# A transformer layer with routed experts on one core: attention scores from 16-bit parts, a row transpose given to the DMA, and a new order of work in the attention loop

## The chip, the core and the metric

The kernel runs on one core of a Trainium2 chip. A core has a matmul engine (TensorE, PE in the profile), a vector engine (VectorE, DVE), a scalar engine (ScalarE, ACT), GpSimd (POOL) and SyncE (SP), which here only issues DMAs. Each engine runs its own instructions in program order and waits for the others by semaphores. The metric is the device time of one execution in microseconds, less is better.

## What is computed

The reference, cut to what matters, for 4 batches of 1024 rows of 512 numbers:

```
def attention(n, ctx):                       # 16 heads of 32; 64 context rows per batch
    q, k, v = split(n @ Wq.T + bq), split(ctx @ Wk.T + bk), split(ctx @ Wv.T + bv)
    s = (q @ k.T * tau + delta) / sqrt(32)
    return merge(softmax(s) @ v) @ Wo.T + bo
def ffn(n):                                  # a shared expert, and the best 2 of 8 by a gate
    shared = silu(n @ sh_up_w + sh_up_b) @ sh_down_w + sh_down_b
    return shared + sum(weight[e] * (silu(n @ up_w[e] + up_b[e]) @ down_w[e] + down_b[e]) for e in top2)
x = x + attention(layernorm(x), ctx_1024)
x = x + ffn(layernorm(x))
```

All of it is fp32. The kernel gets near to fp32 with 16-bit matmuls: a number is kept as a high half (its f16) and a low half (the f16 of what is left), and a product is three matmuls, high by high, high by low and low by high (`PRODUCTS`, `split_products`, L441 to L446).

## The kernel before

The 4096 rows are 32 tiles of 128 rows (`TILES`), eight to a batch (`TB`). The program has a start, an attention loop over the tiles, a loop for the shared expert and the routing, and a loop over 39 slots of 256 rows for the chosen experts. No scheduler is at work: the order on each engine is the order in which its block is written.

**Start.** SP loads x of the first eight tiles, then the context and the weights. VectorE takes the layernorm of nine tiles in one batch, PE turns them and makes keys and values with fp32 matmuls, then projects the queries of the first half group, and the scores of tiles 0 and 1.

**Attention loop, iteration n.** PE turns the probabilities of tile n and the normed rows of tile n-2 (`n_turn`), multiplies the heads of tile n-1 by Wo (`project_o`), the probabilities of tile n by the values (L1455), projects queries for q = n+5 (`project_q`, one block of 128 features by 512 rows), turns the heads of tile n (`oturn`), runs the gate of tile n-2 and the scores of tile n+2. A tile's scores are four fp32 matmuls (L1320, each two records in the trace) and two short ones that add delta (L1322). ScalarE copies what PE turned out of PSUM (`pT`, `nT`, `oT`), takes the exponentials, the guesses of the square roots for the layernorms (`guess`, L573 and L575), the high halves of rows, and the high half of one chunk of expert weights (`early_weights`, L706, which signals `wst_hi`). VectorE takes the maximum and subtracts it (`max_sub`, L938 and L942), adds the projected heads to x (`add_rows`, L1057), divides and splits the heads (`norm_heads`, L1067 to L1077), norms rows for the gate (`norm_rows`, ends with L1085), takes the moments of an x tile ahead (`moments`, L1092 and L1094), makes the low half of the weight chunk (L1122, waits `wst_hi`) and norms the x tile ahead (`norm`, ends with L1102). GpSimd makes the other low halves and two additions of biases. SP loads x, stores the parts and rows, turns x by a transposing DMA (L419), and fills scratch rows with zeros.

The two waits around the weight chunk on VectorE and ScalarE, which the steps below follow, are these:

```
                    if m < TILES:
                        moments(m)
                    if n < TILES:
                        dve.wait_ge(wst_hi, n + 1)
```

**Shared expert and routing.** For each tile PE multiplies up and down; VectorE splits the hidden rows (L1243, L1245), adds x (L1260), and places the rows of all tiles for the chosen experts in small steps between (L1148 to L1235). GpSimd then scatters rows.

## Time and profile before

| | us |
|---|---|
| median of 3 runs | 1067.81 (1067.41 to 1067.93) |
| the profiled execution | 1065.62 |
| its span in the trace | 1063.9 |
| start and first tile, up to tile 2's maximum on VectorE | 86.89 |
| attention loop, from there to tile 31's maximum (29 tiles) | 330.28 |
| from there to the shared expert's steady run | 35.07 |
| shared expert and routing | 196.64 |
| chosen experts | 415.02 |

The page gives busy shares of 92% for PE, 55% for VectorE, 49% for ScalarE and 43% for GpSimd. A row of the timeline gives the start and the length of an instruction or a run of them, the engine, the line, what is written and read, and in brackets how long the engine sat idle before and what it waited for. Lengths overlap a little, since an instruction's end is drawn out while the next has begun; steps are therefore taken from start to start.

### The profile page before, as it was taken

To read this page: it belongs to the slowest core of one execution; us is meant where nothing else is said; L and a number is where in the kernel's file an instruction comes from. 1 tells how busy PE (TensorE), PEld (TensorE's weight loads), DVE (VectorE), ACT (ScalarE), POOL (GpSimd) and SP (SyncE) were. 2 spreads that over 40 slices of the span, in tenths; PEclk is the share of its full clock that TensorE was granted. 3 is DMA by queue.
4 is the path that set the end of the run, shared out by engine and by line. 5 is a ranking of instruction groups with operands and counts; after the bars stand their busy time and mean duration, and the time that the engine had idled before them with its cause. 6 is when DMAs were issued, how large, how long until landed. Compare 5 with 4: busy or idle time off the path is not lost.

```text
span 1063.9 us, 22992 instructions
## 1 busy us (share of the span) xinstructions
PE 982.2 (92%) x8378; PEld 649.1 (61%) x8378; DVE 584.7 (55%) x1089; ACT 516.8 (49%) x894; POOL 462.3 (43%) x382
## 2 busy tenths in 40 slices
PE   2989999999999997789998999999999999999994
PEld 2445555655555554666776776666666667676662
DVE  6928888888887777485443443333333333333331
ACT  2446787787777666573543542232222322232321
POOL 3235666665665555327864601223232323223232
PEclk9989999999999999899999999999999999999998
DMA  9706677677774223458999857666776666666654
GB/s 325 290 11 163 207 238 238 225 220 247 238 205 140 100 80 120 138 162 306 384 360 327 292 174 123 104 101 106 106 105 111 95 111 99 106 102 106 103 87 50
DMA packets 188655, 180.93 MB, mean 170 GB/s; under 512 B 125443, under 2 KB 125958, under 8 KB 188422
## 3 DMA queue, kind: packets, MB, share of 16 engines
q1 hardware_dynamic: 168928, 135.38, 43.6%
q0 software_dynamic: 17792, 42.74, 21.1%
q8 instruction: 73, 1.20, 0.5%
q10 hardware_dynamic: 1830, 1.36, 0.4%
q14 instruction: 32, 0.26, 0.1%
HBM read 61.30 MB, written 91.40 MB: 144 GB/s over the span
## 4 chain that ended last, share of the span: by engine, by line
PE 76%; DVE 13%; DMA 4%; ACT 3%; issue 2%; POOL 1%; SPq 0%; DVEq 0%; ACTq 0%
PE psum L446 61%; PE psum L438 6%; PE psum L1320 5%; DMA arena<-in_ffn_w 2%; PE psum L1322 2%; DVE small L1060 2%; DVE arena L1057 2%; DVE psum L1070 2%; DVE arena L1075 2%; DVE arena L1077 2%; PE psum L1356 1%; DMA arena<-in_x 1%; ACT arena L722 1%; DVE arena L972 1%; PE psum L1455 1%
## 5 line engine op out<-in xcount | busy, mean ns | idle before, releaser
L446 PE MATMUL psum<-arena 128*128 128x256 f16 (+3 forms) x5496 | 761.4, 299 | 10.8 <-ACT arena L681 5.2
L446 PEld LDWEIGHTS psum<-arena 128*128 128x128 f16 (+1 forms) x5496 | 472.8, 98 | 271.3 <-issue 8.5
L910 POOL DMA_INDIRECT out<-arena x78 | 121.0, 1551 | 322.9 <-DVE arena L1307 322.6
L438 PE MATMUL psum<-small,arena 128*128 128x128 f16 x1344 | 97.9, 224 | 47.8 <-POOL arena L809 19.4
L789 ACT ACTIVATE arena<-arena 128x512 f32 x78 | 56.2, 722 | 171.7 <-DVE arena L1307 171.7
L438 PEld LDWEIGHTS psum<-small,arena 128*128 128x128 f16 x1344 | 81.1, 100 | 69.5 <-issue 29.5
L1289 DVE CAST arena<-arena 128x512 f16<-128x512 f32 x78 | 33.3, 427 | 163.4 <-ACT arena L774 163.4
L774 ACT ACTIVATE arena<-psum,small 128x256 f32<-128x256 f32 x156 | 65.4, 470 | 114.6 <-PE psum L446 114.6
L1307 DVE SCALAR_TENSOR_TENSOR arena<-psum,arena 128x512 f32<-128x512 f32 x78 | 58.6, 751 | 95.3 <-PE psum L446 93.5
L814 POOL TENSOR_TENSOR arena<-arena 128x1024 f16<-128x1024 f32 x32 | 68.0, 2125 | 90.8 <-ACT arena L629 90.8
L839 POOL TENSOR_TENSOR arena<-arena 128x512 f16<-128x512 f32 x32 | 47.7, 1492 | 72.4 <-ACT arena L667 72.4
L889 POOL DMA_INDIRECT sorted_rows<-arena x64 | 67.1, 1048 | 18.6 <-issue 9.7
L1320 PE MATMUL psum<-arena 128*128 128x256 f32 x256 | 71.6, 402 | 1.0 <-ACT arena L623 0.9
L696 ACT ACTIVATE arena<-psum 128x2048 f16<-128x2048 f16 x32 | 59.9, 1873 | 9.2 <-PE psum L438 8.3
L681 ACT ACTIVATE arena<-psum 128x1024 f16<-128x1024 f16 x32 | 32.7, 1022 | 57.2 <-PE psum L438 57.2
L1291 DVE TENSOR_TENSOR arena<-arena 128x512 f16<-128x512 f32 x78 | 54.0, 693 | 2.7
L809 POOL TENSOR_TENSOR arena<-arena 128x512 f16<-128x512 f32 x32 | 38.0, 1187 | 38.6 <-ACT arena L612 38.6
L1243 DVE CAST arena<-arena 128x512 f16<-128x512 f32 x32 | 13.9, 434 | 72.0 <-ACT arena L689 71.9
L938 DVE TENSOR_REDUCE small<-psum 128x16 f32<-128x1024 f32 x32 | 39.0, 1218 | 22.5 <-PE psum L1322 22.5
L1320 PEld LDWEIGHTS psum<-arena 128*128 128x128 f32 x256 | 43.4, 189 | 12.5 <-issue 9.2
L1057 DVE SCALAR_TENSOR_TENSOR arena<-psum,arena 128x512 f32<-128x512 f32 x32 | 22.1, 692 | 46.9 <-PE psum L446 46.9
L842 POOL TENSOR_TENSOR arena<-arena 128x512 f32<-128x512 f32 x32 | 43.7, 1366 | 0.0
(152 smaller groups left out, 951.9 us busy)
## 6 DMA issues: line engine op xcount, KB each, us to landing
sorted_rows<-arena SPq DMA_DIRECT2D x26, 804.0 KB, 5.2
arena<-in_ffn_w SPq DMA_DIRECT2D x72, 256.0 KB, 4.1
xrows<-arena SPq DMA_DIRECT2D x32, 512.0 KB, 2.7
arena<-in_x SPq DMA_DIRECT2D x56, 256.0 KB, 4.0
arena<-xrows SPq DMA_DIRECT2D x32, 256.0 KB, 5.6
out<-arena SPq DMA_DIRECT2D x32, 256.0 KB, 4.3
x_parts<-arena SPq DMA_DIRECT2D x24, 256.0 KB, 4.4
arena<-xrows POOLq DMA_DIRECT2D x18, 256.0 KB, 6.3
```

Source lines behind the costliest of these rows:

```text
L438: last = eng.transpose(dst[:, h, k, :], src_hi_lo[:, h, k * P:(k + 1) * P], ident)
L446: last = eng.matmul(dst, lhs(a, k), rhs(c, k), start=(n == 0), stop=(n == 3 * KB - 1))
L696: act.activation(pT, probT_ps, ACT.Copy).then_inc(pT_ready, 1)
L774: ins = act.activation(shid[:, m, :], sup_ps[n % 2][:, a, i, :], ACT.Silu, bias=upb[:, bass.ds(place * KB + m, 1)], scale=1.0 / WSCALE)
L789: act.activation(wbias[:, u, :], downb[:, bass.ds(place, 1), :].rearrange("p o n -> p (o n)"), ACT.Copy, scale=slot_meta[:, n % NMETA, u, ...
L814: pool.tensor_tensor(phl[:, m % 2, LO, :], prob[:, m % 2, :], phl[:, m % 2, HI, :], ALU.subtract).then_inc(plo_done, 1)
L839: pool.tensor_tensor(hl[:, D:], xn2, hl[:, 0:D], ALU.subtract).then_inc(nlo_done, 1)
L889: pool.indirect_dma_start(out=sorted_rows[:, :], out_offset=bass.IndirectOffsetOnAxis(ap=row[:, ROW + k:ROW + k + 1].bitcast(U32), axis=0) ...
L910: pool.indirect_dma_start(out=out[:, :], out_offset=bass.IndirectOffsetOnAxis(ap=slot_meta[:, n % NMETA, u, 0:1].bitcast(U32), axis=0), in ...
L1291: dve.tensor_tensor(lo, hid_a, hi, ALU.subtract).then_inc(shid_split, 1)
L1307: dve.scalar_tensor_tensor(out=sout[:, n % 2, u, :], in0=sdown_ps[u], scalar=slot_meta[:, n % NMETA, u, bass.ds(E + place, 1)], in1=wbias[ ...
L1320: pe.matmul(bank[:, j * 256:(j + 1) * 256], qT[:, qi, g, col:col + P], kblk[:, b, g, :], start=(j == 0), stop=False, skip_group_check=True)
```

## The change

- Scores: keys and queries are kept as f16 halves, and a tile's scores are twelve f16 matmuls (L1380) and two for delta (L1383) in place of four in fp32. tau goes into the queries, so the queries' copy out of PSUM becomes two ScalarE instructions (`q_out`, L643 and L645) and a GpSimd subtraction (`q_lo`, L860); keys take five ScalarE instructions each in place of one.
- Queries are projected for q = n+6, x is normed three tiles ahead and not two, and the scores of tile n+2 are issued in two halves, one before and one after the turn of the heads.
- The normed rows are turned by a transposing DMA from `xrows` (L523) for all tiles but the last two. PE's `n_turn` and ScalarE's copy of it fall away there; the gate of tile n-4 runs in iteration n.
- On ScalarE the chunk's high half (L758) now stands behind the copy of the turned heads (L754). On VectorE the low half of the chunk stays where it was, between `moments` and `norm`.
- The bias of the shared expert is added by VectorE in the shared loop (one more 128x512 addition per tile) and no longer by GpSimd in the attention loop.
- Start: context and key weights are loaded first, keys and values come before the turns, layernorm is taken in two batches (four tiles, five tiles), six blocks of queries are projected before the loop in place of five, and the norms of tiles 9 and 10 stand before the first maximum.

Core of the diff:

```
+        kblk = att(B * QUADS * 4 * SK, F16).rearrange("p (h b g n) -> p h b g n", h=2, b=B, g=QUADS)
...
+        qT = att(2 * KB * 4 * P, F16).rearrange("p (h i k t) -> p h i k t", h=2, i=2, k=KB)
...
+                sp.dma_start(ctx_f, ctxT.rearrange("(k p) (b n) -> p k b n", p=P, b=B)).then_inc(kv_loaded, 16)
+                sp.dma_start(wk_f, wkT.rearrange("(k p) n -> p k n", p=P)).then_inc(kv_loaded, 16)
                 sp.dma_start(x_first[:, 0:HALF, :], x[0:HALF].rearrange("t p n -> p t n")).then_inc(first_loaded[0], 16)
+                sp.dma_start(wv_f, wvT.rearrange("(k p) n -> p k n", p=P)).then_inc(v_loaded, 16)
                 sp.dma_start(x_first[:, HALF:, :], x[HALF:TB].rearrange("t p n -> p t n")).then_inc(first_loaded[1], 16)
...
                         turn_x(sp, m)
+                    if 0 <= n - 2 < TILES - 2:
+                        k = n - 2
+                        sp.wait_ge(xrow_stored[k % 2], 16 * (k // 2 + 1))
+                        if k >= 2:
+                            sp.wait_ge(gate_done, k - 1)
+                        sp.dma_start_transpose(nT[:, k % 2].rearrange("p h k t -> p (h k) t"), xrows_16[k, :, 2 * D:]
+                                               ).then_inc(nT_landed[k % 2], 16)
...
-                    act.activation(qT[:, (q // KB) % 2, q % KB, :], src, ACT.Identity,
-                                   bias=bq_c[:, q % KB:q % KB + 1], scale=1.0 / WSCALE).then_inc(q_ready, 1)
+                    b, dst = q // KB // 2, qT[:, HI, (q // KB) % 2, q % KB, :]
+                    act.activation(dst, src, ACT.Identity, bias=bq_t[:, b, q % KB:q % KB + 1], scale=tau_k[:, b:b + 1])
+                    act.wait_ge(q_ready, q)
+                    act.activation(q_f, src, ACT.Identity, bias=bq_t[:, b, q % KB:q % KB + 1], scale=tau_k[:, b:b + 1]
+                                   ).then_inc(q_hi, 1)
...
+                    for j in range(4):
+                        r = slice(j * DK, (j + 1) * DK)
+                        act.activation(kblk[r, HI, :, g, j * SK:(j + 1) * SK],
+                                       psum[r, g % 2, 0:B * SK].rearrange("p (b n) -> p b n", b=B),
+                                       ACT.Identity, bias=bk_c[r, g:g + 1])
                     act.activation(k_f[:, g], psum[:, g % 2, 0:B * SK].rearrange("p (b n) -> p b n", b=B),
-                                   ACT.Identity, bias=bk_c[:, g:g + 1]).then_inc(k_read, 1)
-
+                                   ACT.Identity, bias=bk_c[:, g:g + 1]).then_inc(k_hi, 1)
...
+                for q in range(KB):
                     q_out(q, src=first_q_ps[q % 2])
+                    x_turned(KB + q)
+                    if q < 3:
+                        x_hi(q + 6)
+                for q in range(KB, KB + 2):
+                    q_out(q, src=first_q_ps[q % 2])
+                    guess_1((TB + q - 3) % 2, q - 3)
+                    x_hi(TB + q - 3)
...
                     act.activation(pT, probT_ps, ACT.Copy).then_inc(pT_ready, 1)
-                    if n >= 2:
-                        n_turned(n - 2)
+                    if n >= 4:
+                        gate_out(n - 4)
                     if n + 1 < TILES:
                         exps(n + 1)
                     if n >= 1:
                         guess_2(n)
+                    q = n + KB + 2
+                    if q < TILES:
+                        q_out(q, 4 * (q // KB) - 4)
+                    if n >= 1:
+                        n_hi(n - 1)
+                    m = TB + n + 3
+                    if m < TILES:
+                        guess_1(m % 2, m - TB)
+                    act.wait_ge(oturn_done, n + 1)
+                    act.activation(oT, turn16_ps, ACT.Copy).then_inc(oT_ready, 1)
                     if n == 1:
                         act.wait_ge(wo_split, 1)
                     act.wait_ge(wstage_loaded[n % 2], 16 * (n // 2 + 1))
                     act.activation(early_weights(n, HI), wstage[:, n % 2, :], ACT.Copy, scale=WSCALE
                                    ).then_inc(wst_hi, 1)
-                    q = n + KB + 1
-                    if q < TILES and n % 4 != 3:
-                        q_out(q, 4 * (q // KB) - 4)
-                    if n >= 1:
-                        n_hi(n - 1)
-                    if q < TILES and n % 4 == 3:
-                        q_out(q, 4 * (q // KB) - 4)
-                    m = TB + n + 2
-                    if n == 0:
-                        guess_1((m - 1) % 2, m - 1 - TB)
-                        x_hi(m - 1)
-                    if m < TILES:
-                        guess_1(m % 2, m - TB)
-                    act.wait_ge(oturn_done, n + 1)
-                    act.activation(oT, turn16_ps, ACT.Copy).then_inc(oT_ready, 1)
-                    if n >= 2:
-                        gate_out(n - 2)
                     if m < TILES:
...
+                    if n + KB + 2 < TILES:
+                        q_lo(n + KB + 2)
                     if n >= 1:
                         pool.wait_ge(nhi_done, n)
                         hl = xrow[:, (n - 1) % 2, D:].bitcast(F16)
                         pool.tensor_tensor(hl[:, D:], xn2, hl[:, 0:D], ALU.subtract).then_inc(nlo_done, 1)
-
-                        x1 = xrow[:, (n - 1) % 2, 0:D]
...
+                first_moments(0, HALF)
+                first_norms(0, 0, HALF)
...
+                        r, c = slice(j * DK, (j + 1) * DK), slice(j * SK, (j + 1) * SK)
+                        ins = dve.tensor_tensor(kblk[r, LO, :, g, c], k_f[r, g], kblk[r, HI, :, g, c], ALU.subtract)
+                    ins.then_inc(kblk_ready, 1)
+                split_values(0)
+                w_lo(gate[:, LO], gate_f, gate[:, HI], 1)
+                w_lo(wq[:, LO], wq_f, wq[:, HI], 2)
+                dve.wait_ge(first_loaded[1], 16)
+                dve.wait_ge(xin_loaded[0], 16)
+                first_moments(HALF, FIRST)
+                split_values(1)
+                first_norms(1, HALF, FIRST)
+                split_values(2)
+                split_values(3)
+                for m in range(TB + 1, TB + 3):
+                    moments(m)
+                    norm(m)
...
+                    dve.wait_ge(x1_loaded[n % NX1], 16 * (n // NX1 + 1))
+                    if n == 0:
+                        dve.wait_ge(shared_bias_loaded, 16)
+                    dve.tensor_tensor(x1_rows[:, n % NX1, :], x1_rows[:, n % NX1, :], shared_bias, ALU.add
+                                      ).then_inc(x1_biased, 1)
...
+                            for k, (h, i) in enumerate(PRODUCTS):
+                                pe.matmul(bank[:, j * 256:(j + 1) * 256], qT[:, h, qi, g, col:col + P],
+                                          kblk[:, i, b, g, :], start=(j == 0 and k == 0), stop=False,
+                                          skip_group_check=True)
...
                     transposes(pe, probT_ps, phl[:, n % 2], PAIRS).then_inc(pturn_done, 1)
-                    if n >= 2:
-                        n_turn(n - 2)
+                    if n >= 4:
+                        pe.wait_ge(olo_done, n)
+                        gate_product(n - 4)
                     if n >= 1:
...
+                    q, c = n + KB + 2, n + 2
...
+                    if c < TILES:
+                        pe.wait_ge(q_ready, 4 * (c // 4) + 4)
+                        pe.wait_ge(sub_done, c)
+                        scores(c, (0,))
...
                     pe.wait_ge(olo_done, n + 1)
-                    if n >= 2:
-                        pe.wait_ge(nT_ready, n - 1)
-                    elif n == 0:
+                    if n == 0:
                         pe.wait_ge(xT_ready, TB)
+                    else:
+                        pe.wait_ge(oT_ready, n)
                     transposes(pe, turn16_ps, ohl, KB).then_inc(oturn_done, 1)
-                    if n >= 2:
-                        gate_product(n - 2)
-                    if not scores_early:
-                        next_scores(n + 2)
-
+                    if c < TILES:
```

What ScalarE runs in iteration n of the attention loop, from the guess for the normed rows to the high half of the x tile ahead. Before (L706 is the weight chunk's high half, L722 the copy of the turned heads, L573 with ln1_mv the guess that waits for `moments`):

```order
L573 ACTIVATE small<-small 128x1 [waits ln2_mv]
L575 ACTIVATE small<-small 128x1 [waits ln2_log]
L706 ACTIVATE arena<-arena 128x512 [waits wstage_loaded0]
L623 ACTIVATE arena<-psum,small 128x512 [waits scores_done,q_mm]
L667 ACTIVATE arena<-arena 128x512 [waits ln2_done]
L573 ACTIVATE small<-small 128x1 [waits ln1_mv]
L575 ACTIVATE small<-small 128x1 [waits ln1_log]
L722 ACTIVATE arena<-psum 128x1024 [waits oturn_done]
L675 ACTIVATE small<-psum 128x8 [waits gate_done]
L612 ACTIVATE arena<-arena 128x512 [waits x_stored0,ln1_done]
```

Now (L758 is the chunk, L754 the copy of the turned heads, L643 and L645 the queries):

```order
L592 ACTIVATE small<-small 128x1 [waits ln2_mv]
L594 ACTIVATE small<-small 128x1 [waits ln2_log]
L643 ACTIVATE arena<-psum,small 128x512 [waits scores_done,q_mm]
L645 ACTIVATE arena<-psum,small 128x512 [waits q_ready]
L709 ACTIVATE arena<-arena 128x512 [waits ln2_done]
L592 ACTIVATE small<-small 128x1 [waits ln1_mv]
L594 ACTIVATE small<-small 128x1 [waits ln1_log]
L754 ACTIVATE arena<-psum 128x1024 [waits oturn_done]
L758 ACTIVATE arena<-arena 128x512 [waits wstage_loaded0]
L631 ACTIVATE arena<-arena 128x512 [waits x_stored1,ln1_done]
```

The chunk has moved from the third place to behind the guess that waits for ln1_mv and behind the copy of the heads; the queries take two rows.

PE, one iteration, from the turn of the probabilities. Before, in the iterations where the scores stand last:

```order
L438 MATMUL psum<-small,arena 128x128 x24
L446 MATMUL psum<-arena 128x512 x12
L1455 MATMUL psum<-arena 128x66 x24
L446 MATMUL psum<-arena 128x512 x12
L438 MATMUL psum<-small,arena 128x128 x8
L446 MATMUL psum<-small,arena 128x8 x12
L1320 MATMUL psum<-arena 128x256 x2
L1322 MATMUL psum<-arena,small 128x512
L1320 MATMUL psum<-arena 128x256 x2
L1322 MATMUL psum<-arena,small 128x512
```

Now:

```order
L446 MATMUL psum<-small,arena 128x128 x16
L454 MATMUL psum<-small,arena 128x8 x12
L454 MATMUL psum<-arena 128x512 x12
L1524 MATMUL psum<-arena 128x66 x24
L454 MATMUL psum<-arena 128x512 x12
L1380 MATMUL psum<-arena 128x256 x6
L1383 MATMUL psum<-arena,small 128x512
L446 MATMUL psum<-small,arena 128x128 x8
L1380 MATMUL psum<-arena 128x256 x6
L1383 MATMUL psum<-arena,small 128x512
```

Eight of the 24 transposes at the top are gone, the gate's product of 128x8 moved ahead of the Wo product, and the scores stand on both sides of the heads' eight transposes.

VectorE at the end of the start, up to the first maximum (L938, now L988). Before:

```order
L1040 TENSOR_SCALAR arena<-arena 128x8x64 [waits v_read]
L1041 SCALAR_TENSOR_TENSOR arena<-arena 128x8x64 [waits pro_dve]
L938 TENSOR_REDUCE small<-psum 128x16 [waits scores_done,xlo_done]
L942 TENSOR_TENSOR arena<-psum,small 128x1024 [waits max_done]
L938 TENSOR_REDUCE small<-psum 128x16 [waits scores_done]
```

Now, where the first rows are the moments and the norm of tile 10 (the same six rows for tile 9 stand before them):

```order
L1001 BN_STATS small<-arena 128x6 [waits xin_loaded1]
L1003 BN_AGGR small<-small 128x2 [waits ln1_stats]
L978 TENSOR_SCALAR small<-small 128x1 [waits ln1_guess]
L980 TENSOR_SCALAR small<-small 128x1 [waits ln1_steps]
L982 TENSOR_SCALAR small<-small 128x1 [waits ln1_steps]
L1010 TENSOR_SCALAR arena<-arena,small 128x512 [waits xlo_done,ln1_steps]
L988 TENSOR_REDUCE small<-psum 128x16 [waits scores_done,xlo_done]
L992 TENSOR_TENSOR arena<-psum,small 128x1024 [waits max_done]
```

Each of the two norms waits for a guess that ScalarE makes behind a block of queries.

## Rows read from the trace of the kernel before

**Rows 1.** Busy time by stage: stretch, its length, busy us (x count) of PE, PEld, DVE, ACT, POOL, clock, DMA share, GB/s.
```profile
0.00:86.89 86.89, 59.43 (x296) 33.87 (x297) 53.51 (x109) 34.52 (x46) 28.10 (x24) 0.92 0.55 192
86.89:417.17 330.28, 311.56 (x2902) 188.69 (x2900) 272.55 (x533) 248.63 (x376) 202.77 (x136) 1.00 0.61 192
```
**Rows 2.** Timeline of PE within one tile of the attention loop.
```profile
232.51 0.62 PE L438 MATMUL psum<-small,arena 128*128 128x128 f16 x8 [0.51 <-DVE arena L1077]
...
233.27 1.11 PE L1320 MATMUL psum<-arena 128*128 128x256 f32 x4
...
236.01 1.51 PE L438 MATMUL psum<-small,arena 128*128 128x128 f16 x24
```
**Rows 3.** Timeline of VectorE, one tile, from its maximum to the next.
```profile
236.28 1.22 DVE L938 TENSOR_REDUCE small<-psum 128x16 f32<-128x1024 f32 x1
...
240.15 0.69 DVE L1057 SCALAR_TENSOR_TENSOR arena<-psum,arena 128x512 f32<-128x512 f32 x1 [1.39 <-PE psum L446]
...
244.03 0.20 DVE L929 TENSOR_SCALAR small<-small 128x1 f32<-128x1 f32 x1
...
244.76 0.55 DVE L1085 TENSOR_SCALAR arena<-arena,small 128x512 f32<-128x512 f32 x1
...
245.95 0.18 DVE L1094 BATCH_NORM_AGGREGATE small<-small 128x2 f32<-128x6 f32 x1
246.05 0.66 DVE L1122 SCALAR_TENSOR_TENSOR arena<-arena 128x512 f16<-128x512 f32 x1
...
247.94 1.22 DVE L938 TENSOR_REDUCE small<-psum 128x16 f32<-128x1024 f32 x1
```
**Rows 4.** Timeline of ScalarE in the same tile.
```profile
242.25 0.61 ACT L706 ACTIVATE arena<-arena 128x512 f16<-128x512 f32 x1
...
246.17 0.29 ACT L573 ACTIVATE small<-small 128x1 f32<-128x1 f32 x1 [0.19 <-DVE small L1094]
...
246.60 1.00 ACT L722 ACTIVATE arena<-psum 128x1024 f16<-128x1024 f16 x1
247.50 0.17 ACT L675 ACTIVATE small<-psum 128x8 f32<-128x8 f32 x1
```
**Rows 5.** Timeline of VectorE in the last tiles of the loop.
```profile
406.21 0.68 DVE L1122 SCALAR_TENSOR_TENSOR arena<-arena 128x512 f16<-128x512 f32 x1
406.81 1.22 DVE L938 TENSOR_REDUCE small<-psum 128x16 f32<-128x1024 f32 x1
...
417.17 1.22 DVE L938 TENSOR_REDUCE small<-psum 128x16 f32<-128x1024 f32 x1
```
**Rows 6.** Timeline of ScalarE there.
```profile
406.33 0.63 ACT L667 ACTIVATE arena<-arena 128x512 f16<-128x512 f32 x1 [2.48 <-DVE arena L1085]
406.86 1.00 ACT L722 ACTIVATE arena<-psum 128x1024 f16<-128x1024 f16 x1
```
**Rows 7.** PE's groups by line and shape: count, then busy us and mean ns of one.
```profile
L446 PE MATMUL psum<-arena 128*128 128x256 f16 x1872 | 210.7, 273 | 0.5 <-DMA arena<-sorted_rows 0.5
...
L1320 PE MATMUL psum<-arena 128*128 128x256 f32 x256 | 71.6, 402 | 1.0 <-ACT arena L623 0.9
```
**Rows 8.** Busy time by stretch, as in rows 1, around two gaps of PE.
```profile
456.70:460.20 3.50, 1.55 (x28) 1.37 (x26) 3.14 (x6) 2.04 (x5) 1.66 (x2) 1.00 0.41 94
422.60:426.00 3.40, 0.12 (x2) 0.12 (x3) 3.23 (x8) 1.28 (x4) 2.12 (x1) 0.98 0.51 154
426.00:429.40 3.40, 3.37 (x41) 3.10 (x41) 1.55 (x4) 2.03 (x4) 1.64 (x2) 0.51 0.00 0
```
**Rows 9.** Timeline of PE in the shared expert, where VectorE holds it.
```profile
481.10 6.82 PE L446 MATMUL psum<-arena 128*128 128x512 f16 x60 [3.49 <-DVE arena L1245]
```
**Rows 10.** Timeline of VectorE there, ahead of the second tile's addition.
```profile
463.09 0.69 DVE L1260 SCALAR_TENSOR_TENSOR arena<-psum,arena 128x512 f32<-128x512 f32 x1 [1.69 <-PE psum L446]
```
**Rows 11.** Timeline of VectorE in a tile where GpSimd is at work beside it.
```profile
259.76 1.12 DVE L1102 TENSOR_SCALAR arena<-arena,small 128x512 f32<-128x512 f32 x1
```
**Rows 12.** Timeline of GpSimd at the same time.
```profile
259.35 1.26 POOL L842 TENSOR_TENSOR arena<-arena 128x512 f32<-128x512 f32 x1
```

464 lines of the change are left out of this document (242 added, 222 removed).

## The prediction

> **What bounds the kernel now.** I read the busy time by stage first, then one tile of the attention loop on each engine. The change touches the start, the attention loop and the additions of the shared expert; the chosen experts stay as they are. In the loop, from tile 2's maximum to tile 31's, PE is busy 311.6 of 330.3 us and VectorE 272.6 [rows 1], so at first sight PE is the bound and anything taken from it is won. Within a tile of 11.66 us (236.28 to 247.94 [rows 3]) both have a gap: PE 0.51 us in front of the turn of the heads, waiting for VectorE's L1077 [rows 2], and VectorE 1.39 us in front of `add_rows`, waiting for PE's L446 [rows 3]. So the period is a ring through both engines, and VectorE has 11.66 - 1.39 = 10.27 us of its own work in each tile. That number matters more than its busy share: whatever PE saves, the period can't fall under it, and a wait in that in-order stream of more than 1.39 us makes the tile longer.
>
> **The change part by part.**
>
> *PE, per tile.* Scores before: 233.27 to 236.01, 2.74 us, of which eight fp32 records at 71.6/256 = 0.28 us are 2.24 [rows 2, 7]. After: twelve f16 matmuls of 256 columns at 210.7/1872 = 0.11 us are 1.35 [rows 7], the delta matmuls stay. Saved 0.9 us. The turn of the normed rows goes: a third of the 24 transposes that take 1.51 us [rows 2], 0.5. The 0.51 us gap before the turn of the heads goes too, since half of the scores now stands there. PE would need 11.66 - 0.51 - 0.9 - 0.5 = about 9.8 us. That is under VectorE's 10.27, so from here on PE's saving is worth nothing more; the most that the loop can win is 11.4 - 10.3, about 1.1 us a tile (11.4 is the mean, 330.28/29).
>
> *The new wait.* VectorE keeps its order: `moments`, then the low half of the weight chunk, which waits for `wst_hi`, then `norm`. ScalarE's order is new: the chunk's high half now comes behind the guess that waits for `moments` of the same iteration, and behind the copy of the turned heads. Before, it was done at 242.25 + 0.61 = 242.86, long before VectorE wanted it at 246.05 [rows 3, 4]. Now VectorE finishes `moments`, and only then may ScalarE start: guess to copy 246.17 to 246.60, 0.43; copy to the next instruction 246.60 to 247.50, 0.90; the chunk 0.61 [rows 4]; with about 0.03 us of signalling at each end (246.13 to 246.17 is one [rows 3, 4]), 2.0 us in which VectorE stands. Queued behind its wait are the chunk's low half, `norm`, and the next tile's maximum; for `norm` waits ScalarE's high half of x, which stands ahead of the copy of the next probabilities, and PE's attention product waits for that copy.
>
> *The ring by steps*, from one maximum to the next on VectorE [rows 3]: maximum and subtraction 236.28 to 240.15 less the 1.39 idle, 2.48; `add_rows` and `norm_heads` to 244.03, 3.88; `norm_rows` and `moments` to the end of L1094 at 246.13, 2.10; the wait 2.0; low half and `norm` 246.05 to 247.94, 1.89. Sum 12.35 us. PE's turn of the heads, on which ScalarE's copy waits, is ready by then: the heads are split 2.10 us before the moments end, and half of the scores (0.9) and eight transposes (0.5) need less. ScalarE must also be free: exponentials, the second query copy and the high half of the normed rows leave it 0.2 to 0.3 us of slack by the same kind of sum, which I count as zero with a remainder below. This holds for iterations 1 to 20, which have moments: 20 times 12.35 = 247.0.
>
> For iterations 21 to 29 there are none, and ScalarE's high half of the normed rows takes the place of the guess: 2.48 + 3.88 + (244.76 + 0.55 - 244.03 = 1.28) to the normed rows; then 0.03, 406.33 to 406.86 0.53, the copy 0.90, the chunk 0.61, 0.03; then the low half to the next maximum 406.21 to 406.81, 0.60 [rows 3 to 6]. Sum 10.34, the same as the 10.36 that the last tiles take now (406.81 to 417.17 [rows 5]). Nine times 10.34 = 93.1. The loop is 340.1 against 330.3 [rows 1]: **+9.8 us**.
>
> *PE's clock.* PE now stands about 12.35 - 9.8 = 2.5 us in each tile, most of it in one gap before the attention product. In a stretch of 3.50 us in which PE was busy 1.55 the granted clock stayed at 1.00, that is 2.4 GHz; after one of 3.40 us with 0.12 busy it stood at 0.51, near 1.2 GHz, for 3.4 us [rows 8]. The gap here lies between. Where the clock falls, the query block behind the gap ends 1 to 2 us later, ScalarE's slack of 0.2 to 0.3 goes and about 0.9 us reach the ring. Nothing to 20 times 0.9 = 18; I take two or three falls, **+2**.
>
> *The start.* Not shown as such before. It has more in its order now: the norms of tiles 9 and 10 before the first maximum (moments are the 0.7 us from 244.76 + 0.55 to 246.05 [rows 3], a norm is the 1.89 less the low half's 0.66, 1.2; twice, some 4 us), a sixth block of queries, and query copies that run through ScalarE and GpSimd in turn. Against it, keys begin before x has come. From above: +5. From below: PE stands 86.89 - 59.43 = 27.5 us there [rows 1]; half of it closed is -13. Those norms and the sixth block would otherwise fall into the first tile, so most of it is moved and not added; following the order by hand I come near to where it was and take **+0.5**.
>
> *The shared expert.* One more addition of 128x512 per tile, about 0.69 as L1260 [rows 10]. In the first tiles VectorE holds PE (3.49 us at 481.10 [rows 9]); of the four additions up to there one fits into the 1.69 us gap [rows 10], one comes after the split that PE waits for, two count: **+1.4**, 0 to 3. Later VectorE has idle time in each tile that covers it.
>
> *The DMA.* Thirty more transposing DMAs, each wanted two tiles after it is issued; they lie on SP behind the loads of the same tile. The chunk's load is issued behind an `add_rows` and read more than a whole tile later, at a DMA share of 0.61 [rows 1]. Nothing in the loop; **+0.5** at the end of the loop where SP issues the first load of the shared expert's rows behind one such transpose. GpSimd loses one addition of 1.26 [rows 12] and gets `q_lo`: covered by its share of 202.8/330.3 [rows 1].
>
> Sum: 9.8 + 2 + 0.5 + 1.4 + 0.5 = 14.2. The profiled execution took 1065.62 with a span of 1063.9; the same sum on it gives 1079.8. The median of the runs is 1067.81, so the forecast is 1067.8 + 14.2 = **1082**.
>
> **A rule weighed.** In a tile where GpSimd's L842 runs from 259.35 to 260.61, VectorE's L1102 takes 1.12 us [rows 11, 12] where an instruction of the same shape, L1085, takes 0.55 [rows 3]. The Trainium skill, "SBUF — State Buffer", on the shared port pair of VectorE and GpSimd, says that it is an exclusive lock held for the whole instruction, and that the loser is blocked fully. The trace agrees here, with 1.12 against 0.55. What it would do is the second rival.
>
> **The rivals.**
>
> 1. *Faster: the start.* If the keys ahead of x close more of PE's 27.5 us than I think, tile 2's maximum comes early and everything moves with it. It decides from 14 us on: at the bound of -13 the kernel is at 1082 - 13.5 = 1068, even with before, and below that only if more than half of the gaps close. For it: keys need nothing of x. Against it: the chain through `q_out`, `q_lo` and the two norms is serial. Chance 0.10 for 1064 to 1071.
> 2. *The shared port.* GpSimd now has two subtractions, `q_lo` and the low half of the normed rows, back to back in the time of VectorE's wait. If the second ends late, it holds up the low half of the chunk or the norm: 1.12 - 0.55 = 0.57 for 20 tiles, +11.4, 1093. By my sum it ends just before. Chance 0.08.
> 3. *The clock falls in every tile*: 18 in place of 2, 1098. Chance 0.07.
> 4. *The DMA is late.* SP waits for landed stores in its order; were the chunk to land 1 us late in each of the 20 tiles, 1102. The DMA is at a share of 0.61 [rows 1]. Chance 0.05.
> 5. *The wait isn't there*, because ScalarE runs ahead of what I read. Then the ring is VectorE's own 10.27 for 20 tiles and some 10.3 for nine, 298, -32 instead of +9.8: 1040. ScalarE is in-order and the guess waits for `moments`, which speaks against it. Chance 0.05.
>
> **How the numbers follow.** The forecast, 1075 to 1089, has 0.65. Slower by over 0.2% (2.1 us, about what a measurement of this kernel can tell from no change) are the forecast and rivals 2 to 4, 0.85; of rival 1 half is faster and half within, with rival 5: faster 0.10, within 0.05. The range of 8 in 10 leaves out rival 5, most of rival 1, rival 4 and half of rival 3: 1070 to 1095.
>
> **What would show it.** In the profile after: VectorE idle about 2.0 us before the low half of the chunk, released by ScalarE's line of the high half, some 20 times 12.3 us from maximum to maximum and then 10.3; no gap of VectorE before `add_rows`; PE waiting for ScalarE's copy of the probabilities before L1524 and busy about 80% of the loop; tile 2's maximum near 87 us. A VectorE gap of under 1 us there, or a period under 11.4, would make the prediction wrong at its main step; a maximum of tile 2 before 80 us would make it wrong at the start.

## The result, and the profile after

| | before | changed |
|---|---|---|
| median of four runs | 1067.61 us | 1118.79 us |
| lowest and highest | 1065.99, 1067.93 | 1113.07, 1121.81 |
| span and granted clock of the profiled run | 1063.9 us | 1111.3 us, 0.942 |

The changed kernel is slower by a ratio of 1.0479 (95% interval 1.0455 to 1.0504), 51 us. The forecast was 1082 us, 14 us slower, with a range of 1070 to 1095. The direction was right and the size was not. The profiled run is the fastest of its four; the others took 1117.91 to 1121.81 us at a granted clock of 0.935 to 0.937. The parts below are those of the profiled run, and add up to its span.

The stages of the changed kernel in the columns of [rows 1]: start, loop from tile 2's maximum to tile 31's, and then the same loop without its first tile and its last tiles.

```profile
0.00:94.20 94.20, 66.05 (x327) 36.12 (x328) 55.54 (x120) 48.96 (x75) 40.42 (x31) 0.86 0.58 196
94.20:458.64 364.44, 308.28 (x2773) 174.88 (x2771) 268.85 (x528) 238.14 (x370) 186.74 (x135) 0.91 0.65 189
...
106.40:360.28 253.88, 214.36 (x1851) 117.51 (x1849) 184.81 (x382) 163.17 (x264) 128.87 (x96) 0.89 0.70 202
```

Against [rows 1] the start is 94.20 - 86.89 = 7.3 us longer and the loop 364.44 - 330.28 = 34.2. The span grew by 47.4, so 5.9 more come behind the loop. PE's clock was 1.00 in the loop before and is 0.91 now; PE was busy 311.56 of 330.28 us there and is 308.28 of 364.44 now.

One tile of the changed loop on VectorE, from one maximum to the next; line numbers are those of the changed kernel (L1176 is the low half of the chunk, L978 to L1010 the norm).

```profile
199.97 1.22 DVE L988 TENSOR_REDUCE small<-psum 128x16 f32<-128x1024 f32 x1
201.23 1.23 DVE L992 TENSOR_TENSOR arena<-psum,small 128x1024 f32<-128x1024 f32 x1
202.37 0.68 DVE L1132 SCALAR_TENSOR_TENSOR arena<-psum,arena 128x512 f32<-128x512 f32 x1
...
208.16 0.18 DVE L1003 BATCH_NORM_AGGREGATE small<-small 128x2 f32<-128x6 f32 x1
...
211.75 0.69 DVE L1176 SCALAR_TENSOR_TENSOR arena<-arena 128x512 f16<-128x512 f32 x1 [3.40 <-ACT arena L758]
...
213.56 1.22 DVE L988 TENSOR_REDUCE small<-psum 128x16 f32<-128x1024 f32 x1
```

The gap of 1.39 us before `add_rows` [rows 3] is gone, and the predicted wait for ScalarE's high half (L758) stands before L1176, but at 3.40 us instead of 2.0, and the tile is 13.59 us long instead of 12.35. The same tile on PE and on ScalarE shows where the 1.4 us more come from.

```profile
197.92 2.75 PE L454 MATMUL psum<-arena 128*128 128x512 f16 x12
202.70 0.89 PE L1524 MATMUL psum<-arena 128*128 128x66 f16 x24 [2.03 <-ACT small L717]
203.43 4.44 PE L454 MATMUL psum<-arena 128*128 128x512 f16 x12
207.71 0.82 PE L1380 MATMUL psum<-arena 128*128 128x256 f16 x6
```
```profile
207.91 0.78 ACT L643 ACTIVATE arena<-psum,small 128x512 f16<-128x512 f32 x1 [3.00 <-PE psum L454]
208.59 0.77 ACT L645 ACTIVATE arena<-psum,small 128x512 f32<-128x512 f32 x1
209.25 0.62 ACT L709 ACTIVATE arena<-arena 128x512 f16<-128x512 f32 x1
...
210.19 1.00 ACT L754 ACTIVATE arena<-psum 128x1024 f16<-128x1024 f16 x1
211.10 0.62 ACT L758 ACTIVATE arena<-arena 128x512 f16<-128x512 f32 x1
```

PE stands 2.03 us before the attention product (L1524). Of the two groups of twelve matmuls of 512 columns, the one before the gap takes 2.75 us and the one behind it, the query block, 4.44. This is the stretch in which the clock falls, by busy time and granted clock (the gap, and what follows the attention product):

```profile
200.67:202.70 2.03, 0.00 (x1) 0.03 (x1) 2.00 (x3) 2.03 (x4) 1.90 (x2) 1.00 0.02 8
...
203.40:206.82 3.42, 3.42 (x16) 1.29 (x13) 3.21 (x9) 1.48 (x4) 2.12 (x1) 0.56 0.77 253
```

0.56 is near 1.2 GHz for most of the query block. The query copies (L643, L645) wait for it, and the guess, the copy of the heads (L754) and the chunk (L758) stand behind them on ScalarE. From tile to tile the maxima are 12.20 to 12.21 us apart where the clock did not fall (4 of 20 tiles) and 13.44 to 13.60 where it did (16 of 20). The gap before L1524 is 2.02 to 2.27 us in 19 of the 20 and 1.65 in the first. Gaps of 2.11 and 2.27 stand once in a tile with a fall and once in one without, and one of 2.02 stands in a tile without, so these traces do not say which tile is spared. Behind those 20 tiles come one of 12.20 (with a fall too: 0.58 from 363.7 to 367.1), four of 10.28 and four of 11.12 to 11.64. In the last four VectorE's low half is longer, with GpSimd beside it:

```profile
423.27 1.54 DVE L1176 SCALAR_TENSOR_TENSOR arena<-arena 128x512 f16<-128x512 f32 x1 [2.12 <-ACT arena L758]
```
```profile
423.00 1.26 POOL L881 TENSOR_TENSOR arena<-arena 128x512 f32<-128x512 f32 x1
```

The start on ScalarE and VectorE: tile 0's exponentials (L650) come at 75.27, behind the second of two query copies, guesses and halves of x and behind VectorE's first maximum, and VectorE stands 13.20 us for the first of these guesses.

```profile
65.79 0.78 ACT L643 ACTIVATE arena<-psum,small 128x512 f16<-128x512 f32 x1 [6.92 <-PE psum L454]
...
72.75 0.63 ACT L631 ACTIVATE arena<-arena 128x512 f16<-128x512 f32 x1 [1.36 <-DVE arena L1010]
75.27 1.06 ACT L650 ACTIVATE arena<-arena 128x1024 f16<-128x1024 f32 x1 [1.89 <-DVE arena L992]
...
81.61 1.88 ACT L738 ACTIVATE arena<-psum 128x2048 f16<-128x2048 f16 x1 [0.74 <-PE psum L446]
```
```profile
67.68 0.21 DVE L978 TENSOR_SCALAR small<-small 128x1 f32<-128x1 f32 x1 [13.20 <-ACT small L594]
...
72.75 1.23 DVE L988 TENSOR_REDUCE small<-psum 128x16 f32<-128x1024 f32 x1
```

The granted clock is part of the longer start as well: 0.86 in the first row of the stages above against 0.92 in [rows 1], and 0.67 from 75.00 to 94.20. The start also varies from run to run: tile 2's maximum lies at 91.88 to 94.91 us in three runs that share every edit up to there (experiments 1, 6 and 7). Then the shared expert where VectorE holds PE; it answers to [rows 9], 3.49 us there:

```profile
513.33 1.66 DVE L1313 TENSOR_TENSOR arena<-arena 128x512 f32<-128x512 f32 x1
...
525.92 8.16 PE L454 MATMUL psum<-arena 128*128 128x512 f16 x60 [5.82 <-DVE arena L1299]
```

### The profile page after: what moved, and what is told of

Its sections match the earlier page's. It is cut to its first block, busy times and chain, and to the rows that moved or that the text cites. A ratio compares the mean times of both kernels' runs of the same rounds, so it can differ in the third digit from the quotient of the medians.

```text
span 1111.3 us, 22852 instructions
## 1 busy us (share of the span) xinstructions
PE 985.7 (89%) x8266; PEld 637.6 (57%) x8266; DVE 606.7 (55%) x1125; ACT 516.6 (46%) x914; POOL 450.3 (41%) x382
## 4 chain that ended last, share of the span: by engine, by line
PE 61%; DVE 16%; ACT 12%; issue 5%; DMA 3%; POOL 1%; SPq 0%; ACTq 0%; DVEq 0%
PE psum L454 58%; ACT arena L738 3%; ACT arena L754 3%; PE psum L446 2%; PE psum L1524 2%; ACT arena L643 1%; DVE small L988 1%; ACT arena L758 1%; DVE arena L1176 1%; ACT arena L645 1%; DMA arena<-in_ffn_w 1%; DVE arena L1010 1%; DVE arena L1104 1%; DVE psum L1145 1%; ACT arena L709 1%
## 5 line engine op out<-in xcount | busy, mean ns | idle before, releaser
L454 PE MATMUL psum<-arena 128*128 128x256 f16 (+3 forms) x5496 | 795.5, 307 | 18.0 <-DVE arena L1299 5.8
L1348 DVE CAST arena<-arena 128x512 f16<-128x512 f32 x78 | 33.3, 427 | 163.4 <-ACT arena L811 163.4
L1366 DVE SCALAR_TENSOR_TENSOR arena<-psum,arena 128x512 f32<-128x512 f32 x78 | 58.5, 750 | 95.6 <-PE psum L454 93.7
L446 PE MATMUL psum<-small,arena 128*128 128x128 f16 x1104 | 84.3, 228 | 22.5 <-DVE arena L1152 14.9
L446 PEld LDWEIGHTS psum<-small,arena 128*128 128x128 f16 x1104 | 68.3, 102 | 40.5 <-issue 20.9
L1176 DVE SCALAR_TENSOR_TENSOR arena<-arena 128x512 f16<-128x512 f32 x32 | 26.6, 832 | 94.4 <-ACT arena L758 94.4
L1524 PE MATMUL psum<-arena 128*128 128x66 f16 x768 | 29.4, 195 | 45.0 <-ACT small L717 37.0
L1380 PE MATMUL psum<-arena 128*128 128x256 f16 x384 | 55.5, 284 | 10.4 <-DVE arena L992 8.1
L860 POOL TENSOR_TENSOR arena<-arena 128x512 f16<-128x512 f32 x32 | 36.9, 1154 | 66.5 <-ACT arena L645 66.5
L1524 PEld LDWEIGHTS psum<-arena 128*128 128x128 f16 x768 | 26.9, 98 | 57.5 <-ACT arena L738 55.1
L643 ACT ACTIVATE arena<-psum,small 128x512 f16<-128x512 f32 x32 | 24.9, 777 | 72.9 <-PE psum L454 72.8
L1380 PEld LDWEIGHTS psum<-arena 128*128 128x128 f16 x384 | 37.0, 101 | 22.3 <-issue 10.1
```

The lines of the kernel that those rows point to most:

```text
L446: last = eng.transpose(dst[:, h, k, :], src_hi_lo[:, h, k * P:(k + 1) * P], ident)
L454: last = eng.matmul(dst, lhs(a, k), rhs(c, k), start=(n == 0), stop=(n == 3 * KB - 1))
L1366: dve.scalar_tensor_tensor(out=sout[:, n % 2, u, :], in0=sdown_ps[u], scalar=slot_meta[:, n % NMETA, u, bass.ds(E + place, 1)], in1=wbias[ ...
L1380: pe.matmul(bank[:, j * 256:(j + 1) * 256], qT[:, h, qi, g, col:col + P], kblk[:, i, b, g, :], start=(j == 0 and k == 0), stop=False, skip ...
L1524: mm = pe.matmul(att_ps[:, r, 0:VW], pT[:, h, r, :], vblk[:, i, n // TB, r, :], start=(k == 0), stop=(k == 2))
```

## The experiments

Two theories on the 51 us. **W and C**: the wait of 2.0 us makes the tile 12.2 us, and the gap that it opens on PE, now that PE has less to do, lets the clock fall, which costs 1.4 us more in most tiles. **L and N**: ScalarE's longer list or PE's query chain is the ring, and wait and clock only show it.

**1. The cast early again** (changed kernel, on ScalarE).

```
                     if n >= 1:
                         guess_2(n)
...
+                    act.wait_ge(wstage_loaded[n % 2], 16 * (n // 2 + 1))
+                    act.activation(early_weights(n, HI), wstage[:, n % 2, :], ACT.Copy, scale=WSCALE
+                                   ).then_inc(wst_hi, 1)
                     q_out(q, 4 * (q // KB) - 4)
...
                     act.activation(oT, turn16_ps, ACT.Copy).then_inc(oT_ready, 1)
...
-                    act.wait_ge(wstage_loaded[n % 2], 16 * (n // 2 + 1))
-                    act.activation(early_weights(n, HI), wstage[:, n % 2, :], ACT.Copy, scale=WSCALE
-                                   ).then_inc(wst_hi, 1)
```

> The changed kernel with one move: ScalarE casts the high half of the weight chunk behind the second row guess, ahead of the query copies, where the kernel before had it. Theory W (VectorE's 2.1 us wait for that cast makes the tile 12.2 us, and the gap that it opens on TensorE lets the granted clock fall, which makes most tiles 13.6): no wait, VectorE's own 10.3 us or a little more sets the tile, granted clock 1.00, the loop 29 x 10.3 to 10.6 = 300 to 307 us against 364, the time 1053 to 1062. Rival L (ScalarE's longer list or TensorE's chain through the query copies is the ring, and the wait only shows it): the tiles stay at 12 us or more, time 1085 to 1118.

Measured: 1056.97 us, ratio to before 0.9907 (0.9876 to 0.9938). 62 us came back by moving one instruction per tile, and the time is now 0.9% under the one before. The loop's 20 tiles:

```profile
91.88:305.69 213.81, 199.57 (x1947) 118.19 (x1945) 204.24 (x402) 174.11 (x277) 144.72 (x101) 1.00 0.89 247
```

213.81 / 20 = 10.69 us, clock 1.00. VectorE waits for nothing in it. That is 0.4 above its own 10.27, and the low half is longer by about as much, 1.19 us for 0.69; it runs while GpSimd subtracts.

```profile
303.28 1.19 DVE L1176 SCALAR_TENSOR_TENSOR arena<-arena 128x512 f16<-128x512 f32 x1
```
```profile
302.76 1.15 POOL L860 TENSOR_TENSOR arena<-arena 128x512 f16<-128x512 f32 x1 [1.05 <-ACT arena L645]
303.88 1.60 POOL L890 TENSOR_TENSOR arena<-arena 128x512 f16<-128x512 f32 x1
```

L is ruled out: ScalarE has the same list, in another order, and the tile is 10.69.

**2. The gap filled, the wait left.**

```
                         project_o(n - 1)
+                    if 1 <= n <= 20:
+                        for _ in range(8):
+                            pe.matmul(turn_ps, oT[:, HI, 0, :], wo[:, HI, 0, :], start=True, stop=True)
```

> The changed kernel with eight extra f16 matmuls of 512 columns per tile in iterations 1 to 20, written to the free turn bank of PSUM ahead of the attention product, so that TensorE is busy for about 1.8 of the 2.0 us that it stands there; their result is not used, nothing else is changed and VectorE's wait stays. Theory C (the fall of the clock costs 1.4 us in some 16 tiles, beyond the wait): granted clock 1.00 in the loop, every one of those tiles at 12.2 us, some 22 us less, 1091 to 1099. Rival N (the clock record is a symptom, the 13.6 us have another cause such as the query copies): 13.6 us stays, time 1113 to 1122, or more by what the added work costs.

Measured: 1094.96 us, ratio 1.028 (1.0246 to 1.0314), 24 us less than the changed kernel, with more work on PE. The 20 tiles are 12.20 to 12.22 us each:

```profile
94.43:338.73 244.30, 233.54 (x2100) 133.37 (x2098) 194.67 (x402) 173.99 (x277) 135.72 (x101) 1.00 0.77 218
```

So the fall of the clock is a cause of its own and costs 24 us by the medians; N is ruled out. The two profiled runs are 20.2 us apart in span: 21.8 in the 20 tiles and 1.7 in the next, less 3.5 in the last eight tiles, which came out longer here (two of them 12.49 and 12.65 us, at a clock of 0.83). ScalarE waits 1.31 us for the query block here against 3.00 above, 1.69 less, as much as the block is shorter. The copy of the heads (L754) comes only 1.38 us earlier in its tile, since ScalarE now waits for VectorE's moments (L592), as it did not in the slow tile; 0.31 us of the slower block were hidden:

```profile
198.40 0.78 ACT L643 ACTIVATE arena<-psum,small 128x512 f16<-128x512 f32 x1 [1.31 <-PE psum L454]
...
200.55 0.29 ACT L592 ACTIVATE small<-small 128x1 f32<-128x1 f32 x1 [0.19 <-DVE small L1003]
```

**3. The cast late, in the kernel before.** The same move as in the change and nothing else.

```
                         guess_2(n)
...
-                    act.wait_ge(wstage_loaded[n % 2], 16 * (n // 2 + 1))
-                    act.activation(early_weights(n, HI), wstage[:, n % 2, :], ACT.Copy, scale=WSCALE
-                                   ).then_inc(wst_hi, 1)
...
                     act.activation(oT, turn16_ps, ACT.Copy).then_inc(oT_ready, 1)
...
+                    act.wait_ge(wstage_loaded[n % 2], 16 * (n // 2 + 1))
+                    act.activation(early_weights(n, HI), wstage[:, n % 2, :], ACT.Copy, scale=WSCALE
+                                   ).then_inc(wst_hi, 1)
```

> The kernel before with one move: the high half of the weight chunk is cast behind the copy of the turned heads. All else of the kernel before stays, the fp32 scores too. Theory W: VectorE waits about 2.0 us and the tile is its own 10.3 plus 2.0, 12.3 instead of the mean 11.4 in 20 tiles, +18: 1086 (1080 to 1092), with the clock at 1.00 since TensorE has some 11.1 us of work in each. Rival H (TensorE is the bound and hides the wait): 1068 to 1071.

Measured: 1094.25 us, ratio 1.0271 (1.0233 to 1.0308), 28 us slower. The wait is as forecast:

```profile
214.04 0.82 DVE L1122 SCALAR_TENSOR_TENSOR arena<-arena 128x512 f16<-128x512 f32 x1 [2.03 <-ACT arena L721]
```
```profile
88.96:356.52 267.56, 231.83 (x2128) 137.07 (x2126) 211.61 (x422) 185.41 (x292) 144.90 (x105) 1.00 0.64 202
```

The tiles are 12.60 us, and 13.23 in one of four, where the query copy stands behind the high half of the normed rows and holds up the chunk. VectorE's own work is 12.60 - 2.03 = 10.57 us here for 10.27 before; in it the normalization, which now lies beside a GpSimd subtraction, takes 0.80 us for 0.55:

```profile
210.39 0.80 DVE L1085 TENSOR_SCALAR arena<-arena,small 128x512 f32<-128x512 f32 x1
```

The clock stays at 1.00, and PE has gaps of 1.16 and 0.34 us in a tile (1.59 and 0.56 in one of four) instead of one of 2.03. The move by itself makes the kernel before slower by 10 us more than expected, which is outside W's range of 1080 to 1092; H is ruled out. Together with experiment 1 it shows that the wait alone does not let the clock fall, nor the rest of the change alone. Which part of the rest is needed, PE's smaller work or the new place of the scores, was not tried.

**4. The norm ahead of the low half, on VectorE** (changed kernel).

```
                         moments(m)
+                    if m < TILES:
+                        norm(m)
                     if n < TILES:
                         dve.wait_ge(wst_hi, n + 1)
...
-                    if m < TILES:
-                        norm(m)
```

> The changed kernel with one swap on VectorE: the normalization of the next x tile comes ahead of the low half of the weight chunk, ScalarE's order stays as changed. VectorE then does 1.2 us of norm while ScalarE copies and casts, and about 0.4 us of wait are left. Theory W: tile 11.0 us, TensorE's gap about 1.2 us, clock at 1.00, 20 x (12.2 - 11.0) + 22 us for the falls, 46 less than 1119: 1068 to 1078. Rival L: ScalarE's list is as long as before, tiles stay at 12 us or more, 1100 to 1118.

Measured: 1070.05 us, ratio 1.0049 (1.0026 to 1.0072). Tiles of 11.00 to 11.02 us, clock 1.00:

```profile
201.79 0.21 DVE L978 TENSOR_SCALAR small<-small 128x1 f32<-128x1 f32 x1 [0.60 <-ACT small L594]
...
203.22 0.69 DVE L1178 SCALAR_TENSOR_TENSOR arena<-arena 128x512 f16<-128x512 f32 x1
```

ScalarE's order is that of the changed kernel and the tile is 2.6 us shorter: what counts is what VectorE does while ScalarE copies and casts. VectorE still waits 0.60 us, now for the guess and not for the cast.

**5. The first maximum early** (experiment 1, and in the start of VectorE):

```
-                for m in range(TB + 1, TB + 3):
-                    moments(m)
-                    norm(m)
+                moments(TB + 1)
                 dve.wait_ge(xlo_done, TB)
                 max_sub(0)
+                norm(TB + 1)
+                moments(TB + 2)
+                norm(TB + 2)
```

> The changed kernel with the weight chunk's high half cast early, as in e1_chunk_early (median 1057.0 us, tile 2's maximum at 91.9 us), and one more move in the start: VectorE does the first tile's maximum before the norms of tiles 9 and 10, in the 13.2 us in which it stood for ScalarE's guess. Theory S (the start is late because the first maximum waits behind those norms, and the second scores behind it): the first maximum at 62 to 65 us instead of 73.9, tile 2's at 85 to 88, time 1050 to 1053. Rival Q (the chain through the query copies, low halves and norms sets tile 2's maximum): it stays at 91 to 92, time 1056 to 1058.

Measured: 1054.05 us, ratio 0.9879 (0.9851 to 0.9906), an interval that overlaps that of experiment 1. The first maximum is at 62.42, as S says, and tile 2's at 91.75, as Q says. S fell as it stood; the time lies between the two forecasts and decides nothing. ScalarE's rows show the next thing in the way: the exponentials are still at 74.82, behind the halves of x, though their input was ready at 64.9.

```profile
74.28 0.63 ACT L631 ACTIVATE arena<-arena 128x512 f16<-128x512 f32 x1 [1.36 <-DVE arena L1010]
74.82 1.04 ACT L650 ACTIVATE arena<-arena 128x1024 f16<-128x1024 f32 x1
```

**6. The last tiles filled** (experiment 1, on PE).

```
+                    if q >= TILES and n + 1 < TILES:
+                        for _ in range(10):
+                            pe.matmul(turn_ps, oT[:, HI, 0, :], wo[:, HI, 0, :], start=True, stop=True)
                     pe.wait_ge(olo_done, n + 1)
```

> e1_chunk_early with ten extra f16 matmuls of 512 columns per tile in iterations 26 to 30, into the free turn bank, where the query projection has ended and TensorE stands 2.35 us for the heads; their result is not used. Theory C (three of the last tiles take 11.6 us because TensorE's clock falls in that gap): those tiles at 10.2 to 10.6, 4 us less, 1053 or a little under if the routing stage behind gains too. Rival P (TensorE's own chain without the queries is 11.6 long): no change or up to 2 us more, 1056 to 1059.

Measured: 1050.36 us, ratio 0.9842 (0.9816 to 0.9867). The same three tiles, in experiment 1 and here:

```profile
363.94:398.74 34.80, 27.75 (x260) 17.78 (x260) 23.81 (x42) 19.48 (x28) 13.76 (x10) 0.79 0.39 114
```
```profile
365.71:394.50 28.79, 28.54 (x291) 17.09 (x290) 23.54 (x43) 18.91 (x28) 13.54 (x9) 1.00 0.48 138
```

11.6 us a tile became 9.6, and P is ruled out. Without its query block PE stood 2.35 us in each, and the clock was at 0.79.

**7. Without the shared expert's bias** (experiment 1, on VectorE; its waits go with it).

```
-                    dve.tensor_tensor(x1_rows[:, n % NX1, :], x1_rows[:, n % NX1, :], shared_bias, ALU.add
-                                      ).then_inc(x1_biased, 1)
```

> e1_chunk_early without VectorE's addition of the shared expert's bias to the 32 x1 tiles and without its wait: that bias is left out of the output. By the prediction's sum two of the first four additions count, 1.4 us: 1055.6. Rival D (read in the trace of the changed kernel: collisions with GpSimd's subtractions and a deeper fall of the clock where TensorE waits for the split of the hidden rows make it 3.5 to 5 us): 1052 to 1053.5.

Measured: 1050.09 us, ratio 0.9843 (0.9821 to 0.9865), 6.9 less than with it. From the first split of the hidden rows to the first output of a chosen expert experiment 1 takes 650.81 - 436.18 = 214.6 us and this one 642.98 - 437.04 = 205.9, so the additions cost 8.7 there and 6.9 by the medians, more than D's 5. PE's wait for VectorE is what it was before the change, 3.49 us:

```profile
468.39 5.44 PE L454 MATMUL psum<-arena 128*128 128x512 f16 x60 [3.49 <-DVE arena L1299]
```

The clock of the first seven tiles, in experiment 1 and then here, says what a later VectorE adds: two stretches of 0.92 and 0.88 become 1.00.

```profile
436.18:458.82 22.64, 18.38 (x196) 12.47 (x193) 16.63 (x38) 13.78 (x28) 4.58 (x4) 0.92 0.59 168
458.82:487.91 29.09, 23.25 (x253) 16.36 (x251) 21.24 (x41) 12.44 (x29) 16.50 (x20) 0.88 0.60 205
```
```profile
437.04:457.07 20.03, 16.69 (x195) 11.98 (x193) 15.32 (x36) 13.78 (x28) 4.41 (x4) 1.00 0.60 188
457.07:482.13 25.06, 21.57 (x253) 15.93 (x251) 16.83 (x38) 12.44 (x29) 15.31 (x18) 1.00 0.65 222
```

**8. GpSimd's addition behind the low half of the probabilities** (experiment 2, on GpSimd).

```
+                    if n + 1 < TILES:
+                        p_lo(n + 1)
                     if n < TILES:
                         pool.tensor_tensor(xres[:, n % 2, :], xres[:, n % 2, :], bo_b, ALU.add
                                            ).then_inc(xres_biased, 1)
-                    if n + 1 < TILES:
-                        p_lo(n + 1)
```

> e2_filled_gap (the changed kernel with TensorE's gap filled in iterations 1 to 20, median 1095.0 us) with one swap on GpSimd: the addition of the output bias comes behind the low half of the probabilities instead of ahead of it. Theory G (the last tiles take 11.14 instead of 10.28 us because VectorE's low half of the chunk takes 1.54 instead of 0.69 us beside that addition): 0.69 us again for it and tiles of 10.3 to 10.6 in iterations 26 to 29, some 3 us less, 1092. Rival M (the low half is slowed by something else, such as the memory or the DMA): 1.54 us stay, 1095. In iterations 1 to 20 nothing changes by either.

Measured: 1110.73 us, ratio 1.0407 (1.0364 to 1.0451), 16 slower instead of 3 faster. The low half is back at 0.69 us in the last tiles, as G says, but these tiles are 10.95 us and not 10.3 to 10.6: the addition now meets VectorE's normalization of the rows, which the expectation had overlooked, there and in all tiles before:

```profile
308.89 1.22 DVE L1159 TENSOR_SCALAR arena<-arena,small 128x512 f32<-128x512 f32 x1
```
```profile
308.56 1.27 POOL L883 TENSOR_TENSOR arena<-arena 128x512 f32<-128x512 f32 x1
```

1.22 - 0.55 = 0.67 us, and the tile is 12.89 instead of 12.22, 0.67 longer, in iterations 1 to 20. This collision on VectorE's ring is paid in full in every tile.

**9. The start in another order, and the last tiles filled** (experiments 1, 5 and 6, and on ScalarE):

```
...
+                act.activation(wo[:, HI], wo_f, ACT.Copy, scale=WSCALE)
+                act.activation(wo_f, wo_f, ACT.Copy, scale=WSCALE).then_inc(w_scaled, 1)
+                exps(0)
                 for q in range(KB, KB + 2):
                     q_out(q, src=first_q_ps[q % 2])
                     guess_1((TB + q - 3) % 2, q - 3)
                     x_hi(TB + q - 3)
-                exps(0)
...
-                act.activation(wo[:, HI], wo_f, ACT.Copy, scale=WSCALE)
-                act.activation(wo_f, wo_f, ACT.Copy, scale=WSCALE).then_inc(w_scaled, 1)
```

GpSimd's low halves of the output weights and of tile 0's probabilities move ahead of those query blocks in the same way.

> The cast early and the last tiles filled as in e6_tail_filled (median 1050.4 us), the first maximum early as in e5_max_first (where tile 2's maximum stayed at 91.8 us), and now ScalarE's and GpSimd's order of the start changed too: the casts of the output weights and the exponentials of tile 0 come ahead of query blocks 4 and 5 and the guesses of tiles 9 and 10, and on GpSimd the low halves of the output weights and of tile 0's probabilities come ahead of those blocks. Theory A (the start is late because tile 0's exponentials stand on ScalarE behind two query copies, two guesses and two halves of x): ScalarE's copy of the first turned probabilities at about 75 us instead of 81.2, tile 2's maximum at 85 to 87, time 1043 to 1046. Rival Q (the sixth query block and the query chain set it): tile 2's maximum stays within 1 us of 91.8, time 1048 to 1051.

Measured: 1045.05 us, ratio 0.9809 (0.9784 to 0.9834), the fastest kernel of the study. The first copy of turned probabilities and tile 2's maximum:

```profile
64.78 1.06 ACT L650 ACTIVATE arena<-arena 128x1024 f16<-128x1024 f32 x1 [2.69 <-DVE arena L992]
...
74.71 1.86 ACT L738 ACTIVATE arena<-psum 128x2048 f16<-128x2048 f16 x1
```
```profile
84.90 1.22 DVE L988 TENSOR_REDUCE small<-psum 128x16 f32<-128x1024 f32 x1
```

A is borne out: 84.90 instead of 91.75, with the sixth query block where it was, and well below the 91.88 to 94.91 among which the start varies. The kernel before had 86.89.

**10. Half of the gap filled** (experiment 2 with four matmuls for eight).

> The changed kernel with four instead of eight extra matmuls of 512 columns in TensorE's gap in iterations 1 to 20, about 0.9 us of its 2.0. Theory C (any such gap left open lets the clock fall in proportion): some 8 of 20 tiles still at 13.6 us, time 1102 to 1110. Rival E (the fall needs the gap as long as it is, half of it filled is as good as all): every tile at 12.2 us and the granted clock 1.00 as with eight, time 1092 to 1098.

Measured: 1098.45 us, ratio 1.03 (1.026 to 1.034). Tiles of 12.20 to 12.22 us and a clock of 1.00, with a gap of 1.41 us left:

```profile
193.31 0.89 PE L1527 MATMUL psum<-arena 128*128 128x66 f16 x24 [1.41 <-ACT small L717]
```

E is borne out, its time range (to 1098) missed by 0.5 us: here a gap of 1.41 us in each tile costs nothing by the clock, and gaps of 2.02 to 2.27 cost 1.4 us in 16 of 20. The extra matmuls shorten the gap and add to PE's work at once, so the runs don't say which of the two keeps the clock up.

## Why the prediction was right in direction and wrong in size

The 47.4 us of the span, part by part:

| Step of the prediction | Forecast | In the profile |
|---|---|---|
| start, tile 2's maximum | +0.5 | +7.3 |
| ring with the wait, 29 tiles | +9.8 | +6.4, and +4.2 for the last tiles' collisions and one slow tile |
| PE's clock in the loop | +2 | +23.6 |
| shared expert's additions | +1.4 | +5.4 |
| the rest | +0.5 | +0.5 |

**What bounds it** was right. PE's saving was worth nothing, the wait took the place of the 1.39 us gap, and VectorE waits where the prediction says. **The new wait** was right: 2.03 us in experiment 3 and 2.02 to 2.03 in the changed kernel where the clock did not fall, for a forecast of 2.0. **The ring by steps** gave 12.35 and 10.34; measured are 12.21 (experiment 2) and 10.28. In the table's second row, 20 x 12.21 + 9 x 10.28 = 336.7, less 330.28, is 6.4. The last four tiles add 4 x 0.86 for the low half beside GpSimd's addition and 0.5 where one is 11.64, and the first tile behind the 20 adds 0.2, with a low half of 0.91 us. Rival 2 (the shared port) had the mechanism right and the place wrong: not the two subtractions in the 20 tiles, but the output bias in the last four. In experiment 1 it is a subtraction, 1.19 for 0.69 us, in every tile.

**PE's clock** is the step that failed. The prediction put "two or three falls, +2", at 0.9 us each. There were 16 in 20 tiles, at 13.59 - 12.21 = 1.38 us: 266.1 us for these tiles less 244.2 is 21.9, and one more tile of 12.20, for 10.51 in experiment 2, adds 1.7. Both factors were off. The size: the query block took 4.44 - 2.75 = 1.69 us longer, inside the forecast's 1 to 2, and with ScalarE's slack of some 0.3 this gives the 1.38; the forecast took 0.9 from the low side. The number: the prediction read in [rows 8] that a stretch of 3.50 us with 1.55 busy kept its clock and one with 0.12 busy lost it, found its own gap "between", and took the mild end. Rival 3, "the clock falls in every tile", was right in kind; it had a chance of 0.07 and a price of 18. With one kind of gap that repeats in every tile, the honest spread ran from none to nearly all of them, not two or three. Experiment 2 leaves the wait as it was and takes the falls away, and 24 us go by the medians, 20.2 in the profiled pair.

**The start** failed as well. The prediction set 5 us of added order against some of PE's 27.5 us of gaps and took +0.5. It had listed the norms of tiles 9 and 10, but not that tile 0's exponentials stand behind them on ScalarE, and the output weights' casts behind those. Experiment 5 shows that VectorE's order alone is not it, experiment 9 that it takes ScalarE's and GpSimd's order with it: 94.20 in the changed kernel, 91.88 to 94.91 with the early cast, 84.90 with all three. The lower clock of the start (0.86 for 0.92) is in these numbers too, and its share was not tried. The prediction has no term for it there. Rival 1 (the start saves more) didn't come, but experiment 9 shows that 2 us below the old start were there to be had.

**The shared expert** was too small. From the first split to the first output of a chosen expert it went from 657.23 - 450.12 = 207.1 to 703.80 - 491.31 = 212.5, +5.4 for 1.4. The count of additions was right: of the four up to there, two count. What was left out is that both of these meet GpSimd's subtraction (1.65 and 1.66 for 0.68 us), 3.3 us for the forecast's 1.4, that routing behind them comes later and meets GpSimd in turn, and that PE's wait grows from 3.49 to 5.82 and takes the clock with it: the 60 matmuls take 8.16 us where they took 6.82. Experiment 7 puts the whole at 7 to 9 us; without the additions the stretch is 205.9 us, 1.2 under the kernel before. How this splits into additions, collisions and clock was not tried.

**The range** ended at 1095 because the fall of the clock in every tile was left half outside. The changed kernel without falls in 20 tiles (experiment 2) is at 1095.0.

What stays open: why the three other runs of the changed kernel are 5 to 9 us longer than the profiled one. Their lower clock (0.935 to 0.937 for 0.942) fits falls in more tiles, but the four spared tiles of the 20 would give 5.5 us at most, and there is no trace of these runs. Also open is what spares a tile, and whether the length of PE's gap or its work around it decides.
